# Stacked high and low parts in the filter stage, and attention with 512 queries per key block

### What does this kernel compute?

```python
t = t + attn(_ln_t(t))      # t: (4, 1024, 64)
t = t + filters(_ln_t(t))

def attn(x):
    q, k, v = x @ Wq.T, x @ Wk.T, x @ Wv.T
    scores = where(causal, q @ k.T * 64 ** -0.5, -inf)
    return softmax(scores) @ v

def filters(x):             # expert i sees the first 1024 / (1, 2, 4, 8) positions
    for i, frac in enumerate((1, 2, 4, 8)):
        xi = x[:, :T // frac]
        # 16 filters: causal convolution with phi and with phi * (-1)**t, each then
        # multiplied by its own 64x64 matrices, summed over the filters
        si = spectral(xi, sigma, phi, M_phi_plus[i], M_phi_minus[i])
        si += sum(shift(xi, j) @ M_u[i, j] for j in range(3))
        outs.append(pad(si))
    return sum(outs * weights)
```

### Which lines change?

In the filter stage the pair of batches becomes the outer loop and the filter the inner one, so there are 32 passes (pair, filter) of two convolution steps each. The high parts of a batch go to partitions 0 to 63 and its low parts to partitions 64 to 127 of one stack; the mixing matrices are 128x128 with the 64x64 matrix's high and low parts side by side as columns, and the same on both halves of the partitions. One matmul then gives (high + low) times high on output partitions 0 to 63, and (high + low) times low on 64 to 127; at the end of a pair ScalarE moves the upper half down and VectorE adds it. Mixing of a pass comes after the first convolution of the next. Evictions are now 64 partitions by 512 columns, four to a step on each of ScalarE and VectorE (before: 128 partitions, 256, 256 and 512 columns). The residual is added with 64 output partitions for each batch by itself. The taps come behind the first pass's convolutions.

In attention the key block is 128 keys by up to 512 queries, 12 blocks to a batch where there were 10 of 256 by 256. The row-maximum scores use the same 128-row query operand in both matmuls, with a full k_low, whose lower half is copied to k_one. The order of the work of a batch changes with it, and the last batch is no longer closed in two parts (6 tiles and 2 tiles).

```diff
-    a.q_parts = sb("q_parts", [128, L], F32R)
-    a.k_high = sb("k_high", [128, L], F32R)
-    a.q_row = sb("q_row", [128, L], F32R)
-    a.k_one = sb("k_one", [128, L], F32R)
+    a.qk = sb("qk", [128, 4, L], F32R)
+    a.q_parts, a.k_high, a.q_row, a.k_one = (a.qk[:, j, :] for j in range(4))
+    a.k_low = sb("k_low", [128, L], F32R)
...
-                        mm = nc.tensor.matmul(out[:, 0:n], q_row[0:C, queries], k_one[0:C, at:at + n], start=False, stop=not last)
+                        mm = nc.tensor.matmul(out[:, 0:n], q_parts[:, queries], k_low[:, at:at + n], start=False, stop=not last)
...
+                def scores_t(b, n):
+                    half, kt = blocks[n]
+                    lo, hi = window(n)
+                    if kt == 0:
+                        pe.wait_ge(row_ready, SPANS * b + 2 * (half + 1))
+                        if half == 0:
+                            at_least(pe, row_kept, b)
+                            at_least(pe, one_ready, b)
                     at_least(pe, probs_ready, BLOCKS_T * b + n - 1)
-                    queries = slice(SPAN * d, SPAN * (d + 1))
-                    for j in range(2):
-                        keys = slice(SPAN * g + 128 * j, SPAN * g + 128 * (j + 1))
-                        out = ps_t[n % 2][:, SPAN * j:SPAN * (j + 1)]
-                        nc.tensor.matmul(out, k_high[:, keys], q_parts[:, queries], start=True, stop=False)
-                        mm = nc.tensor.matmul(out, k_one[0:C + 2, keys], q_row[0:C + 2, queries], start=False, stop=d != g)
-                        if d == g:
-                            mm = nc.tensor.matmul(out, a.ident_bf[:, :], a.mask_t[:, j, :, :].rearrange("p a b -> p (a b)"),
-                                                  start=False, stop=True)
-                    mm.then_inc(st_ready, 1)
-                def attend(b, d, g):
-                    n = blocks.index((d, g))
+                    keys, out = slice(128 * kt, 128 * (kt + 1)), ps_t[n % 2][:, 0:hi - lo]
+                    nc.tensor.matmul(out, k_high[:, keys], q_parts[:, lo:hi], start=True, stop=False)
+                    if lo == SPAN * (kt // 2):
+                        nc.tensor.matmul(out[:, 0:SPAN], a.ident_bf[:, :], a.mask_t[:, kt % 2, :, :].rearrange("p a b -> p (a b)"),
+                                         start=False, stop=False)
+                    nc.tensor.matmul(out, k_one[0:C + 2, keys], q_row[0:C + 2, lo:hi], start=False, stop=True).then_inc(st_ready, 1)
+                def attend(b, n):
+                    half, kt = blocks[n]
+                    lo, hi = window(n)
                     pe.wait_ge(probs_ready, BLOCKS_T * b + n + 1)
-                    if g == 0:
-                        at_least(pe, ot_ready, SPANS * b + d)
-                        if d == 0:
+                    if kt == 0:
+                        at_least(pe, ot_ready, HALVES * b + half)
+                        if half == 0:
                             at_least(pe, v_ready, b)
-                    for j in range(2):
-                        mm = nc.tensor.matmul(ps_o[0:C + 1, 0:SPAN], v_one[:, 2 * g + j, :],
-                                              probs[n % 2][:, SPAN * j:SPAN * (j + 1)],
-                                              start=(g == 0 and j == 0), stop=(g == d and j == 1))
-                    mm.then_inc(pv_done, 1)
-                def turn_back(b, d, rows):
-                    pe.wait_ge(ot_ready, SPANS * b + d + 1)
-                    pe.wait_ge(row_ready, SPANS * b + rows)
+                    nc.tensor.matmul(ps_o[0:C + 1, lo - H * half:], v_one[:, kt, :], probs[n % 2][:, 0:hi - lo],
+                                     start=(kt == 0), stop=True, skip_group_check=True).then_inc(pv_done, 1)
...
                 def batch(b, first=False, last=False):
                     scores(b, 0)
                     scores(b, 1)
-                    maxima(b, 0, back=0)
+                    maxima(b, 0)
                     if not last:
                         tokens(b + 1)
-                    scores_t(b, 0, 0)
                     scores(b, 2)
-                    maxima(b, 1, back=0)
-                    attend(b, 0, 0)
-                    scores_t(b, 1, 0)
+                    maxima(b, 1)
+                    scores_t(b, 0)
+                    scores_t(b, 1)
                     scores(b, 3)
-                    maxima(b, 2, back=0)
-                    scores_t(b, 1, 1)
-                    attend(b, 1, 0)
-                    turn_back(b, 0, rows=3)
-                    attend(b, 1, 1)
-                    scores_t(b, 2, 0)
-                    maxima(b, 3, back=1)
-                    scores_t(b, 2, 1)
-                    attend(b, 2, 0)
-                    scores_t(b, 2, 2)
-                    attend(b, 2, 1)
-                    turn_back(b, 1, rows=4)
-                    attend(b, 2, 2)
-                    scores_t(b, 3, 0)
-                    if not last:
-                        normed(b + 1, 0)
-                    scores_t(b, 3, 1)
-                    attend(b, 3, 0)
-                    turn_back(b, 2, rows=4)
-                    scores_t(b, 3, 2)
-                    attend(b, 3, 1)
-                    if not last:
-                        normed(b + 1, 1)
-                    scores_t(b, 3, 3)
-                    attend(b, 3, 2)
-                    if not last:
-                        project(b + 1)
-                    attend(b, 3, 3)
-                    turn_back(b, 3, rows=4)
+                    attend(b, 0)
+                    maxima(b, 2)
+                    scores_t(b, 2)
+                    attend(b, 1)
+                    scores_t(b, 3)
+                    attend(b, 2)
+                    maxima(b, 3)
+                    attend(b, 3)
+                    scores_t(b, 4)
+                    scores_t(b, 5)
+                    turn_back(b, 0)
+                    for n in range(4, BLOCKS_T):
+                        attend(b, n)
+                        if n + 2 < BLOCKS_T:
+                            scores_t(b, n + 2)
+                        if n == 5:
+                            turn_back(b, 1)
+                        if not last:
+                            if n in (6, 8):
+                                normed(b + 1, (n - 6) // 2)
+                            if n == BLOCKS_T - 2:
+                                project(b + 1)
+                    turn_back(b, 2)
                     if not last:
                         values(b + 1)
+                    turn_back(b, 3)
...
                 batch(B - 1, last=True)
-                keep_x2(B - 1, 0, EARLY)
-                keep_u(B - 1, 3, 0, EARLY)
-                keep_x2(B - 1, EARLY, TILES)
-                keep_u(B - 1, 4, EARLY, TILES)
+                keep_x2(B - 1)
+                keep_u(B - 1)
...
-                    nc.vector.tensor_copy(q_row[0:C, :], q_parts[0:C, :].bitcast(F32)).then_inc(q_ready, 1)
                     dve.wait_ge(k_high_ready, b)
-                    nc.vector.tensor_tensor(k_one[0:C, :].rearrange("p (h n) -> p h n", h=2), ps_s[0:C, 2:4, :],
-                                            k_high[0:C, :].bitcast(F32).rearrange("p (h n) -> p h n", h=2),
+                    nc.vector.tensor_tensor(k_low[:, :].rearrange("p (h n) -> p h n", h=2), ps_s[:, 2:4, :],
+                                            k_high[:, :].bitcast(F32).rearrange("p (h n) -> p h n", h=2),
                                             ALU.subtract).then_inc(k_ready, 1)
+                    nc.vector.tensor_copy(q_row[0:C, :], q_parts[0:C, :].bitcast(F32)).then_inc(row_kept, 1)
...
                 def batch(b, first=False, last=False):
                     maximum(b, 0)
+                    maximum(b, 1)
                     if not first:
                         center_x2(b - 1)
-                    maximum(b, 1)
                     maximum(b, 2)
                     maximum(b, 3)
-                    output(b, 0)
                     if first:
                         norm_stats(nc, dve, g, B - 1)
                     if not last:
...
                         norm_scale(nc, dve, g, B - 1)
                     else:
                         norm_x2(b - 1)
+                    output(b, 0)
                     if not last:
                         norm_x(b + 1)
                     output(b, 1)
+                    if not last:
+                        split_qk(b + 1)
                     output(b, 2)
-                    if last:
-                        center_x2(b, 3, 0, EARLY)
-                    else:
-                        split_qk(b + 1)
                     output(b, 3)
                     if not last:
                         take_values(b + 1)
...
                 with dve.Fori(1, B - 1) as b:
                     batch(b)
                 batch(B - 1, last=True)
-                norm_x2(B - 1, 3, 0, EARLY)
-                center_x2(B - 1, 4, EARLY, TILES)
-                norm_x2(B - 1, 4, EARLY, TILES)
```

(100 more changed lines are left out.)

### What does the profiler show before the change?

How to read it: one execution, slowest core, us unless ns; L and a number is a source line. 1 busy time by engine, 2 the same in 40 slices (tenths; PEclk the granted TensorE clock), 3 DMA queues, 4 the chain that set the end, 5 groups by cost and what they waited for, 6 DMA issues and landing times. The chain is left out here.

```text
span 1077.0 us, 10674 instructions
## 1 busy us (share of the span) xinstructions
PE 924.0 (86%) x3402; PEld 562.8 (52%) x3402; DVE 664.4 (62%) x742; ACT 408.8 (38%) x563; POOL 543.6 (50%) x363
## 2 busy tenths in 40 slices
PE   5668888878788778966698989797999999999997
PEld 2223333323233223322245555467888888888886
DVE  0798998999999999999735547552322222322322
ACT  4445564646474655543024232231222222222221
POOL 3567887878888788756403094923112212213110
PEclk8879998989999899988868587788999999999998
DMA  8677897879788888866195300000112111121110
GB/s 191 219 263 251 303 307 281 297 246 306 268 310 273 265 296 279 314 216 216 43 117 57 84 1 0 0 1 1 40 40 78 39 53 65 39 71 46 39 39 39
DMA packets 66274, 161.36 MB, mean 150 GB/s; under 512 B 23635, under 2 KB 24165, under 8 KB 66229
## 3 DMA queue, kind: packets, MB, share of 16 engines
q1 hardware_dynamic: 66244, 161.01, 46.9%
HBM read 158.73 MB, written 2.26 MB: 149 GB/s over the span
## 5 line engine op out<-in xcount | busy, mean ns | idle before, releaser
L425 POOL TENSOR_TENSOR prod<-hidden,c_wide 128x1024 f32<-128x1024 f32 x128 | 306.3, 2405 | 113.5 <-PE ps_y L513 75.2
L513 PE MATMUL ps_y<-prod,ident 128*128 128x512 f32 x512 | 262.5, 648 | 74.1 <-POOL prod L425 74.0
L816 DVE TENSOR_TENSOR_SCAN hidden<-decay,ps_d 128x1024 f32<-128x1024 f32 x99 | 226.4, 2287 | 13.0 <-DVE ps_d L802 1.9
L513 PEld LDWEIGHTS ps_y<-prod,ident 128*128 128x128 f32 x512 | 100.2, 205 | 229.0 <-POOL prod L425 116.8
L1712 PE MATMUL ps_conv<-hankel,u_high 128*128 128x512 f32 (+1 forms) x768 | 214.3, 360 | 0.0
L1712 PEld LDWEIGHTS ps_conv<-hankel,u_high 128*128 128x128 f32 x768 | 138.3, 189 | 24.4
L1712 PE MATMUL ps_conv<-hankel,u_low 128*128 128x512 f32 (+1 forms) x384 | 138.0, 359 | 0.0
L1582 POOL CAST block_mix<-even 64x256 fp32r (+1 forms) x32 | 12.6, 394 | 230.6 <-PE ps_head L1692 229.5
L802 DVE TENSOR_TENSOR ps_d<-ps_x,b_wide 128x1024 f32<-128x1024 f32 x99 | 121.2, 1225 | 6.1 <-ACT dtx L681 2.0
L1839 DVE TENSOR_TENSOR k_high<-ps_conv,q_parts 128x256 fp32r<-128x256 f32 x32 | 13.6, 425 | 126.4 <-ACT tail L1812 74.2
L1839 DVE TENSOR_TENSOR k_one<-ps_conv,q_row 128x256 fp32r<-128x256 f32 x32 | 13.6, 425 | 115.1 <-ACT tail L1812 63.2
(11 more groups left out here) (269 smaller groups left out, 1424.2 us busy)
## 6 DMA issues: line engine op xcount, KB each, us to landing
b_wide<-bc_rows SPq DMA_DIRECT2D x128, 512.0 KB, 5.3
c_wide<-bc_rows SPq DMA_DIRECT2D x128, 512.0 KB, 4.9
hankel<-filters SPq DMA_DIRECT2D x16, 1026.0 KB, 5.2
plus<-in_M_phi_plus SPq DMA_DIRECT2D x2, 1024.0 KB, 11.0
minus<-in_M_phi_minus SPq DMA_DIRECT2D x2, 1024.0 KB, 16.3
x_pair<-in_x SPq DMA_DIRECT2D x2, 768.0 KB, 8.5
bc_rows<-dt_low SPq DMA_DIRECT2D x8, 128.0 KB, 4.6
out<-plus SPq DMA_DIRECT2D x2, 512.0 KB, 3.1
```

The source lines that it names most:

```text
L425: nc.gpsimd.tensor_tensor(prod[k % PAIR][:, :], hidden[k % DEEP][:, :], c_wide[s % BC_DEEP][:, :], ALU.mult).then_inc(prod_ready, 1)
L513: mm = nc.tensor.matmul(out, ident[:, :], halves(prod[k % PAIR])[h], start=False, stop=(s == N - 1))
L816: nc.vector.tensor_tensor_scan(hidden[k % DEEP][:, order], left[:, order], right[:, order], 0.0, ALU.mult, ALU.add).then_inc(hidden_ready, 1)
```

### How fast was the old version?

| | before |
|---|---|
| median of 3 runs | 1088.44 us (1081.15 to 1089.23) |
| profiled execution: its time, its span | 1078.87 us, 1077.0 us |
| mean granted TensorE clock | 0.907 |
| PE busy | 924.0 us (86%), 3402 instructions |
| PEld busy | 562.8 us (52%) |
| DVE busy | 664.4 us (62%), 742 instructions |
| ACT busy | 408.8 us (38%), 563 instructions |
| POOL busy | 543.6 us (50%), 363 instructions |

### Faster or slower?

The kernel now needs 5.0% less time.

The changed kernel takes 1029.34 us (median of four runs, 1027.54 to 1034.15), the kernel before 1084.8 us in the same comparison: a ratio of 0.9499, 95% interval 0.9448 to 0.955, so about 55 us less. The forecast was 1063 us, with 1077 to 1046 as its range.

What follows compares the result with a forecast made beforehand. From the first convolution to the end TensorE was taken as never idle, so its matmuls set the filter stage's time. Sum: 1088.4 - 30 - 1.5 + 4 + 3 = about 1064 us, stated as 1063, range 1046 to 1077.

Steps and rivals of the forecast that it cites:

- The step that failed: Attention: columns stay the same in number and TensorE's time goes by columns, so little is gained there.
- The filter stage: Filter stage mixing on TensorE: 90 us for 16 filters becomes 60 us for 32 passes, removing 30 us on the path.
- 1.5 at the end: End of the filter stage: shorter last mixing, with the extra fold counted, gives 1 to 2 us less.
- evictions hide: Filter-stage pass of 8.98 us: 4.9 us of ScalarE and 5.4 us of VectorE evictions fit behind convolutions.
- The way named to a slower end: Filter stage: if high and low parts don't overlap, evictions need 10.3 us a pass, 43 us in all, about 1106 us.
- Closing the last batch whole: End of attention: VectorE's norm chain on eight tiles runs in full on the path, 4 us more.
- The q_row copy: Attention batch boundaries: the 1.67 us copy stands before the third output, 1 us for each of three boundaries.

### Why was the prediction wrong?

**The step that failed** was that attention gains little because its columns stay the same in number and TensorE's time goes by columns: attention was to take 3 us more and took 24 us less. Here columns set the time only between neighbours of the same form (all on 64 rows, or all on 66 or 128). In the kernel before each of the 48 pieces of the row-maximum scores had its second term on 64 rows, between matmuls on 128 rows, and each passage from one form to the other cost about 0.19 us on top of the columns at the full granted clock: a masked 512-column piece took 0.90 us before and 0.52 us with 66 rows in the second term. At the half clock a passage cost about 0.3 us. The traces show the cost as a weight load of 0.18 to 0.20 us (0.28 to 0.31 us at the half clock) that starts only with its own matmul at such a passage, and beside the matmul before it where a term on 66 rows stands between ones on 128. The change put both terms on 128 rows, for the sake of one operand; the count of columns and instructions of these scores didn't move. This is the main cause of the unforeseen gain: the kernel before with only this term widened to 128 rows took 1056.3 us, 23.9 us less than before on the same chip, which is all that the changed attention by itself gave (23.5 us less, 1056.65 us); widened to 66 rows it took 1056.0 us, 20.2 us less than before on its chip. Both repeat high parts in this term and leave out the product with the low part of k. In the changed kernel the terms read the same tensors with 64 rows and with 128, so it is the number of rows and not the tensor that counts. With the second term back on 64 rows the changed kernel took 1062.5 us instead of 1029.3 us (the two were timed in different comparisons; in the traces attention is 185.0 us against 157.8). Not all of this is the passages themselves: the mean granted clock in attention was 0.76 in the kernel before and 0.81 with the term widened, 0.82 in the changed kernel and 0.71 with the term back on 64 rows. What the clock gave of the 24 us wasn't separated.

The sign was in the profile before. At the half clock the row-maximum scores, one on 128 rows and one on 64, took 0.51 us for 256 columns, while the key-block scores, one on 128 rows and one on 66, ran 256 columns in 0.21 us:

```profile
...
601.01 0.58 PE L1064 MATMUL ps_s<-k_high,q_parts 128*128 128x256 f32 x1
601.52 0.58 PE L1065 MATMUL ps_s<-k_one,q_row 64*128 64x256 f32 x1
...
606.87 0.41 PE L1092 MATMUL ps_t<-q_row,k_one 66*128 66x256 f32 x1
607.08 0.41 PE L1091 MATMUL ps_t<-q_parts,k_high 128*128 128x256 f32 x1
...
```

The prediction took the column rate from the filter stage, where all matmuls have 128 rows, and carried it over without reading attention's own starts.

**The filter stage** was forecast right. Its mixing was to take 60 us where it took 90: the terms high by high, low by high and high by low became one matmul on stacked parts, 10 matmuls a pass (4 of 256 columns and 6 of 512). Forecast 1.86 us a pass and a pass of 8.98 us; measured 1.88 and 9.01. The filter stage alone took 30.9 us off the kernel, against 31.5 forecast (30 of mixing, 1.5 at the end). That evictions hide was right too: eight on each engine a pass, 5.5 us of VectorE and 4.7 us of ScalarE, and no wait of TensorE between mixing and convolution. The way named to a slower end, evictions one behind the other at 10.3 us a pass, didn't occur: the two engines' work of a pass adds up to 10.2 us and the pass took 9.01, so the evictions overlapped.

**Closing the last batch whole** was given 4 us; the seam between attention and the filter stage grew by 2.4 us. The price rested on the mean of the norm's longest operation in all of attention, 1.04 us, while behind the last batch of the changed kernel it took 0.69 us; that goes the right way, but no run isolates it.

**The q_row copy** was given 1 us at each of three boundaries. The copy (high parts of q, for the key-block scores) does stand before the third output (1.82 us at the second boundary of the changed kernel, then TensorE waits 0.53 us for that output). But the copy no longer stands before the low part of k, and from the start of the low part of q to the first score of the next batch the changed kernel takes 6.1, 5.9 and 5.7 us at the three boundaries, the kernel before 5.9, 7.8 and 8.6. So no loss is seen.

**The blocks and the order** bring nothing measurable: with the filter stage of before and the second term on 128 rows the old ones give 1056.3 us, the new ones 1056.65 us. With it on 64 rows they even lose: 1062.5 us against 1049.3 us, both with the changed filter stage, on one chip. The mean granted clock in attention was 0.71 with the new ones and 0.77 with the old; what in them loses there wasn't isolated.

The sum, by experiments: 30.9 us from the filter stage and 23.5 from attention make 54.4 of about 55 us. The forecast had 31.5 and -7 (3 for the boundaries and 4 for the seam).

### What carries over to other kernels?

Before pricing a TensorE stage by columns, read how far apart its matmuls start, form by form. Here each matmul on 64 rows between two on 128 cost 0.38 us more than its columns at the full clock. Widening an operand beyond 64 rows, with rows that do no harm to the result, can be cheaper than the smaller matmul. Where a product is split into parts, stack them so that one matmul of full height does several terms. Take a rate for a term only from rows of the same stage and the same forms.

### What did the runs show of the hardware?

- A matmul on 64 rows between two on 128 rows cost 0.38 us more than its columns at the full granted clock (0.90 us for the piece, against 0.52 with 66 rows) and 0.55 us at the half (1.49 against 0.94 with 128 rows). Behind a mask it was 0.39 us at the half (1.48 against 1.09).
- At each such passage the weight load, 0.18 to 0.20 us at the full clock, started together with its own matmul. Between score terms of 66 and 128 rows it ran beside the matmul before.
- The kernels with row-maximum matmuls on 64 rows had less of the full clock in attention: a mean of 0.71, 0.72, 0.76 and 0.77 in four of them, and 0.81 to 0.84 in the four without. In the second batch the changed kernel was at 0.50 for 17.8 us and then at 0.98. With 64 rows in all row-maximum matmuls the clock was at 0.50 for 17.0 us and at 0.58 in the 8 us behind, and with 64 rows in the second term alone it was still at 0.50 through the 25.2 us from the batch's start, with TensorE 96% busy:

```profile
...
598.30:615.50 17.20, 16.08 (x44) 8.40 (x43) 11.65 (x28) 6.05 (x10) 3.02 (x2) 0.50 0.45 133
615.50:623.50 8.00, 8.00 (x17) 3.53 (x17) 4.86 (x10) 0.63 (x2) 0.00 (x0) 0.50 0.00 0
...
```
- An eviction of 64 partitions by 512 columns took as long as one of 128 partitions: 689 against 681 ns on VectorE, 593 against 607 ns on ScalarE.
